# Attention stage rewritten: PSUM redivided, maxima over 1024 scores, stacking through DRAM, mixing in blocks

**Trace summary.** How to read it: one execution, slowest core, us unless ns; L and a number is a source line. 1 busy time by engine, 2 the same in 40 slices (tenths; PEclk the granted TensorE clock), 3 DMA queues, 4 the chain that set the end, 5 groups by cost and what they waited for, 6 DMA issues and landing times. The chain is left out here.

```text
span 3204.7 us, 37424 instructions
## 1 busy us (share of the span) xinstructions
PE 2773.1 (87%) x13555; PEld 1268.8 (40%) x13555; DVE 1794.9 (56%) x2682; ACT 1067.9 (33%) x1345; POOL 654.4 (20%) x363
## 2 busy tenths in 40 slices
PE   7999812999999678889989988888998886999998
PEld 6888711555555331222222223222232112444443
DVE  3655577544456445677667674677746653334434
ACT  2222211222222022555335552355525452222222
POOL 0000043000000001334324352233524352000000
PEclk9999956999999677999999999999999898999999
DMA  3112124010012220101001010010101002010010
GB/s 118 53 66 79 40 105 164 15 41 27 26 44 76 76 66 1 47 21 47 21 27 47 21 47 22 27 49 19 47 21 47 21 27 80 27 53 27 26 53 27
DMA packets 80736, 147.84 MB, mean 46 GB/s; under 512 B 15681, under 2 KB 15809, under 8 KB 80193
## 3 DMA queue, kind: packets, MB, share of 16 engines
q1 hardware_dynamic: 78560, 141.22, 14.0%
q10 hardware_dynamic: 2016, 4.52, 0.4%
HBM read 82.40 MB, written 37.88 MB: 38 GB/s over the span
## 5 line engine op out<-in xcount | busy, mean ns | idle before, releaser
L1517 ACT ACTIVATE att_probs<-att_score_ps,att_exp_scale 128x1024 f32<-128x1024 f32 x512 | 556.1, 1112 | 590.2 <-PE att_score_ps L1777 528.9
L1616 DVE TENSOR_REDUCE att_maxes<-att_aux_ps 128x1 f32<-128x512 f32 x1024 | 645.8, 681 | 182.0 <-PE att_aux_ps L1751 179.8
L1751 PE MATMUL att_aux_ps<-att_keys,att_queries 96*128 96x512 f16 x1024 | 377.5, 400 | 127.0 <-DVE att_maxes L1616 100.6
L1433 POOL TENSOR_TENSOR att_prob_sums<-att_probs 128x1024 f32<-128x1024 f32 x64 | 154.2, 2421 | 908.1 <-ACT att_probs L1517 908.1
L1777 PE MATMUL att_score_ps<-att_queries,att_keys 98*128 98x512 f16 x1024 | 311.4, 391 | 23.7 <-ACT att_probs L1517 18.2
L1438 POOL TENSOR_TENSOR att_prob_sums<-att_prob_sums,att_probs 128x1024 f32<-128x1024 f32 x128 | 307.5, 2426 | 31.1 <-ACT att_probs L1517 31.0
L1751 PEld LDWEIGHTS att_aux_ps<-att_keys,att_queries 96*128 96x128 f16 x1024 | 86.6, 97 | 554.0 <-DVE att_maxes L1616 504.5
L1792 PE MATMUL att_mix_ps<-att_probs,att_v 128*32 128x512 f32 x2048 | 280.1, 619 | 0.0
L836 POOL TENSOR_TENSOR ffn_var_eps<-ffn_moments,ffn_eps 128x4 f32<-128x4 f32 x16 | 3.2, 201 | 1007.0 <-DVE ffn_moments L940 1007.0
L973 DVE TENSOR_TENSOR ffn_hidden<-ffn_up_ps,ffn_gated 128x512 f32<-128x512 f32 x88 | 60.7, 690 | 258.9 <-ACT ffn_gated L869 258.9
L976 DVE SCALAR_TENSOR_TENSOR ffn_hidden<-ffn_up_ps,up_scale,ffn_gated 128x512 f32<-128x512 f32 x96 | 71.9, 749 | 231.9 <-ACT ffn_gated L869 231.3
(11 more groups left out here) (188 smaller groups left out, 5011.1 us busy)
## 6 DMA issues: line engine op xcount, KB each, us to landing
ffn_x_tok<-after_stage SPq DMA_DIRECT2D x16, 1024.0 KB, 8.0
att_x_tok<-after_stage SPq DMA_DIRECT2D x16, 1024.0 KB, 6.7
ternary_raw<-in_L_ffn_w SPq DMA_DIRECT2D x3, 2816.0 KB, 18.2
ret_x_t<-in_L_attn_x_T SPq DMA_DIRECT2D x8, 1024.0 KB, 7.1
ret_x_tok<-in_L_attn_x SPq DMA_DIRECT2D x8, 1024.0 KB, 5.2
after_stage<-ret_total SPq DMA_DIRECT2D x8, 1024.0 KB, 5.0
after_stage<-ffn_total SPq DMA_DIRECT2D x8, 1024.0 KB, 5.3
att_queries<-att_qk_hi SPq DMA_DIRECT2D x128, 64.0 KB, 2.0
```

What stands on the lines that cost most here:

```text
L1433: nc.gpsimd.tensor_tensor(sums, probs[:, (unit - 2) % PROBS], probs[:, unit % PROBS], ALU.add).then_inc(pooled, 1)
L1517: nc.scalar.activation(probs[:, unit % PROBS], score_ps[:, unit % 2], ACT.Exp, scale=exp_scale[:, 0:1]).then_inc(exp_made, 1)
L1616: nc.vector.tensor_reduce(maxes[:, t // HALVES, t % HALVES:t % HALVES + 1], aux_ps[:, bank], AX.X, ALU.max).then_inc(maxed, 1)
L1751: last = nc.tensor.matmul(aux_ps[:, bank], queries[0:3 * HEAD, buffer, j, qt * P:(qt + 1) * P], keys[0:3 * HEAD, buffer, j, kh * CHUNK:(kh ...
```

**Timings so far.**

| | us |
| --- | --- |
| median of the runs | 3208.34 |
| the profiled execution's span | 3204.7 |
| TensorE busy over the span | 2773.1 (87%) |
| VectorE busy | 1794.9 (56%) |
| ScalarE busy | 1067.9 (33%) |
| GpSimd busy | 654.4 (20%) |
| DMA, mean over the span | 46 GB/s |

**Task.**

```python
def lora_linear(x, W, b, Bm, Am):
    out = jnp.einsum('bld,od->blo', x, W) + b
    upd = jnp.einsum('blr,or->blo', jnp.einsum('bld,rd->blr', x, Bm), Am)
    return out + SCALING * upd
q = _split(lora_linear(x, Wq, bq, Bq, Aq))
k = _split(lora_linear(x, Wk, bk, Bk, Ak))
v = _split(lora_linear(x, Wv, bv, Bv, Av))
scores = jnp.einsum('bhqd,bhkd->bhqk', q, k) * SCALE
attn = jax.nn.softmax(scores, axis=-1)
out = jnp.einsum('bhqk,bhkd->bhqd', attn, v)
out = out.transpose(0, 2, 1, 3).reshape(B, L, H * hd)
return lora_linear(out, Wo, bo, Bo, Ao)
...
x = _layernorm(x + _L1_attn_ref(x, ...), axis=-1)
```

**Modification.** PSUM is divided anew: two banks for the second scores, each of one head and 512 columns; two pairs of banks for the maxima, so that one reduction covers 1024 keys of a row; one bank (`fill_ps`) for everything else, the softmax sums among it; and one for the mixing. Each exponential covers one head. GpSimd adds up six key tiles where it took four. Mixing is done for two key tiles at a time. The reciprocal is taken of one column of each 32x32 square of the transposed sums and spread again by a second transpose. Queries and keys are stored to DRAM and loaded back in stacked order. Projections are spread in parts over several units, and the residual is kept in `x_tok`.

```diff
-    PROBS = 4
-    POOLED = 4
+    RING = 4
+    BLOCK = 2
+    POOLED = 6
+    M_FIRST, M_UNITS = 3, 25
+    R_UNIT = 29
+    def fill_plan(b, g):
...
+        if g == 0:
+            add("v", 6, 2, 2)
+            add("v", 7, 4, 1)
...
+                for t in range(TILES):
+                    add("o", t, (5, 7, 9, 11, 13, 15, 18, 20)[t], 1 if t == 5 else 2)
+                for t in range(4):
+                    add("q", t, 22 + 2 * t, 1 if t == 3 else 2)
+        if g == 1:
+            for t in range(4):
+                add("q", t, (2, 8, 18, 23)[t], (6, 6, 5, 6)[t])
...
+        if g == 3 and is_last(b):
+            for t in range(TT):
+                add("o", t, 24 + 2 * t, 2)
+        return plan
+    def max_tiles(e):
+        bounds = [MAXES * min(max(u - M_FIRST, 0), M_UNITS) // M_UNITS for u in (e, e + 1)]
+        return range(*bounds)
-        score_ps = psum("score_ps", [P, 2, PAIR, CHUNK])
-        aux_ps = psum("aux_ps", [P, 2, CHUNK])
+        score_ps = psum("score_ps", [P, PAIR, CHUNK])
+        max_ps = psum("max_ps", [P, 2, HALVES, CHUNK])
+        fill_ps = psum("fill_ps", [P, CHUNK])
         mix_ps = psum("mix_ps", [P, CHUNK])
-        sum_ps = psum("sum_ps", [P, CHUNK])
@@ SyncE @@
+            def stack_step(n, use, parity):
+                need(sp, scored, (n - 1) * SCORES)
...
+                for pair in range(G_HEADS // PAIR):
+                    for which, target in enumerate((queries, keys)):
+                        heads = slice(PAIR * pair, PAIR * pair + PAIR)
+                        sp.dma_start(target[0:3 * HEAD, parity, heads, :],
+                                     scratch[parity][which].rearrange("j r d s -> (r d) j s")[:, heads]
+                                     ).then_inc(stacked[parity][pair], 16)
+            def store_qk(m, use, parity):
...
+                    for row, part in enumerate(parts):
+                        sp.dma_start(scratch[parity][which][:, row], part[:, which]
+                                     ).then_inc(qk_stored[parity][which], 16)
@@ ScalarE @@
-                nc.scalar.activation(probs[:, unit % PROBS], score_ps[:, unit % 2], ACT.Exp,
+                nc.scalar.activation(probs[:, kt % RING, PAIR * pair + i], score_ps[:, i], ACT.Exp,
                                      scale=exp_scale[:, 0:1]).then_inc(exp_made, 1)
@@ VectorE @@
-                    nc.vector.tensor_reduce(maxes[:, t // HALVES, t % HALVES:t % HALVES + 1], aux_ps[:, bank],
-                                            AX.X, ALU.max).then_inc(maxed, 1)
+                nc.vector.tensor_reduce(row_max[:, t:t + 1], max_ps[:, t % 2], AX.XY, ALU.max, negate=True
+                                        ).then_inc(maxed, 1)
-                nc.vector.reciprocal(recip[:, half, at], sum_ps[:, at]).then_inc(recip_made, 1)
+                dve.wait_ge(sum_ready, h + 1)
+                nc.vector.transpose(sums_turned[:], fill_ps[:]).then_inc(sum_turned, 1)
+                dve.wait_ge(sum_turned, h + 1)
+                squares = sums_turned[:].rearrange("p (a c) -> p a c", c=SQUARE)
+                nc.vector.reciprocal(recip_turned[:], squares[:, :, 0]).then_inc(recip_small, 1)
+                dve.wait_ge(recip_small, h + 1)
+                need(dve, z_made, h)
+                nc.vector.transpose(recip[:].rearrange("p (a c) -> p a c", c=SQUARE),
+                                    recip_turned[:].unsqueeze(2).to_broadcast((P, CHUNK // SQUARE, SQUARE))
+                                    ).then_inc(recip_made, 1)
@@ TensorE @@
+            def max_scores(b, g, n, t):
...
+                need(pe, maxed, n * MAXES + t - 1)
+                for kh in range(HALVES):
+                    last = nc.tensor.matmul(max_ps[:, t % 2, kh], queries[0:3 * HEAD, parity, j, qt * P:(qt + 1) * P],
+                                            keys[0:3 * HEAD, parity, j, kh * CHUNK:(kh + 1) * CHUNK],
+                                            start=True, stop=True)
+                last.then_inc(m_ready, 1)
+            def weigh(b, n, g, half, part):
+                pe.wait_ge(exp_made, n * SCORES + PAIR * (half * HALF_UNITS + 2 * BLOCK * (part + 1)))
...
+                for kt in range(BLOCK * part, BLOCK * (part + 1)):
+                    for j in range(G_HEADS):
+                        last = nc.tensor.matmul(mix_ps[j * HEAD:(j + 1) * HEAD, :],
...
+            def sum_up(n, half):
+                h = n * HALVES + half
+                for kt in range(POOLED, KEY_TILES):
+                    for j in range(G_HEADS):
+                        nc.tensor.matmul(fill_ps[j * HEAD:(j + 1) * HEAD, :], ones[:, 0:HEAD], probs[:, kt % RING, j],
+                                         start=(kt == POOLED), stop=False)
+                pe.wait_ge(pooled, (h + 1) * ADDS)
+                for j in range(G_HEADS):
+                    last = nc.tensor.matmul(fill_ps[j * HEAD:(j + 1) * HEAD, :], ones[:, 0:HEAD], prob_sums[:, j],
+                                            start=False, stop=True)
+                last.then_inc(sum_ready, 1)
+                    for e in range(UNITS):
+                        if e == R_UNIT and has_next(b, g):
+                            wait_taken(*taken)
+                            turn_maxes(n + 1)
+                            taken = (b, g, n, "r", 0)
+                        tiles = list(max_tiles(e)) if has_next(b, g) else []
+                        score(n, g, e, 0)
+                        for t in tiles[:1]:
+                            max_scores(b, g, n + 1, t)
+                        for kind, t, begin, end, ends in plan[e]:
+                            if begin == 0:
+                                wait_taken(*taken)
+                                taken = (b, g, n, kind, t)
...
+                        score(n, g, e, 1)
+                        for t in tiles[1:]:
+                            max_scores(b, g, n + 1, t)
+                        if e % (2 * BLOCK) == 0:
+                            if e > 0:
+                                part = e // (2 * BLOCK) - 1
+                                weigh(b, n, g, part // BLOCKS, part % BLOCKS)
...
+                        if e == HALF_UNITS:
+                            wait_taken(*taken)
+                            sum_up(n, 0)
+                            taken = (b, g, n, "s", 0)
```

More of the change, by code:

```diff
@@ L1226, in attention_phase, with is_last, is_first, add @@
-    NORM_UNITS = (8, 10)
+    RING = 4
+    BLOCK = 2
+    BLOCKS = KEY_TILES // BLOCK
+    POOLED = 6
+    ADDS = 2 * (POOLED - 1)
+    TILES = SEQ // P
+    LOADS = 2 * 16
+    STORES = 3 * 16
+    M_FIRST, M_UNITS = 3, 25
+    R_UNIT = 29
+    PRODUCTS = 3 * KT
+    SQUARE = 32
+    def is_last(b):
+        return isinstance(b, int) and b == BATCH - 1
+    def is_first(b):
+        return isinstance(b, int) and b == 0
+    def fill_plan(b, g):
+        plan = {e: [] for e in range(UNITS)}
+        def add(kind, t, first, units):
+            whole = TT if kind == "t" else PRODUCTS
+            for u in range(units):
+                plan[first + u].append((kind, t, whole * u // units, whole * (u + 1) // units, u == units - 1))
+        if g == 0:
+            add("v", 6, 2, 2)
+            add("v", 7, 4, 1)
+            if is_first(b):
+                for t in range(4):
+                    add("q", t, (6, 11, 18, 23)[t], 5)
+            else:
+                for t in range(TILES):
[3 more added lines that the diff above has]
+        if g == 1:
+            for t in range(4):
+                add("q", t, (2, 8, 18, 23)[t], (6, 6, 5, 6)[t])
+        if g == 2 and not is_last(b):
+            for t in range(2 * KT):
+                add("t", t, 2 + t, 1)
+            for t in range(4):
+                add("q", t, (10, 13, 18, 23)[t], (3, 3, 5, 6)[t])
+        if g == 3 and not is_last(b):
+            for t in range(4):
+                add("q", t, (2, 5, 8, 12)[t], (3, 3, 4, 4)[t])
+            for t in range(6):
+                add("v", t, 21 + 2 * t, 1 if t == 5 else 2)
+        if g == 3 and is_last(b):
+            for t in range(TT):
+                add("o", t, 24 + 2 * t, 2)
+        return plan
@@ L1266, in attention_phase @@
         mix_ps = psum("mix_ps", [P, CHUNK])
-        sum_ps = psum("sum_ps", [P, CHUNK])
+        scratch = [[nc.dram_tensor("att_%s_rows%d" % (name, parity), (G_HEADS, 3, HEAD, SEQ), F16,
+                                   kind="Internal").ap() for name in ("query", "key")] for parity in range(2)]
         constants_set, key_ones_set = sem("constants_set"), sem("key_ones_set")
@@ L1300, in over_batches, with has_next, has_previous @@
             body(BATCH - 1)
[L1302 to L1342, removed]
+        def has_next(b, g):
+            return not (is_last(b) and g == GROUPS - 1)
+        def has_previous(b, g):
+            return not (is_first(b) and g == 0)
         @block.sync
@@ L1462, in body @@
                     n = b * GROUPS + g
-                    for unit in range(UNITS):
```

(202 more changed lines are left out.)

450 lines of the change are left out of this document (159 added, 291 removed).

**Estimate beforehand.** The prediction took TensorE to bound the attention stage, where the change acts. It summed 3208 - 68 (sums) - 80 (idle time) - 25 (tail, mixing) + 20 (fill bank, scratch DMAs) = 3055 us, range 2960 to 3150.

**After the run.** Change in run time: +1.9%.

| | before | after |
| --- | --- | --- |
| median of four runs, us | 3209.11 (3207.06 to 3225.86) | 3275.0 (3273.61 to 3280.8) |
| the profiled execution's span, us | 3204.7 | 3271.9 |
| TensorE busy over the span, us | 2773.1 (87%) | 2684.1 (82%) |
| GpSimd busy, us | 654.4 (20%) | 952.4 (29%) |
| DMA, mean over the span | 46 GB/s | 53 GB/s |

The kernel is slower: the ratio of after to before is 1.0193, with a 95% interval of 1.016 to 1.0225. TensorE works 89 us less over the span, and the span is 67 us longer.

What follows compares the result with a forecast made beforehand.

Steps and rivals of the forecast that it cites:

- sums: Attention stage: softmax sums on TensorE go from five sets of matmuls per half to three, saving 68 of 168.9 us.
- half of TensorE's idle time: Attention stage: wider maxima free VectorE by about 100 us, so 80 of TensorE's 169 us idle come back.
- tail and mixing: Half of the last output tiles move from tail into attention stage, and mixing blocks switch less: 25 us saved.
- the single fill bank and the scratch DMAs: One bank instead of two for projections, and scratch DMAs due before a step's third unit: 20 us lost together.
- The third term: Last output tiles moved from the tail into the attention stage, and mixing in blocks switching less: 25 us saved.
- Reductions of 1024 scores: Attention-stage maxima on VectorE: half as many reductions of twice the width, likely 5 to 10% below 635 us.
- the reciprocals with their transposes: Softmax reciprocals: 114 us were to become some 50 us.
- The other side: TensorE stands about 1 us behind each of some 200 single fill bank uses: 3255 us; chance of slower 0.07.

**Why the prediction was wrong.**

The main cause of the outcome: queries and keys now go through DRAM, and the stores of a step (three or six of 256 KB) are issued at its very end, in SyncE's one queue, ahead of the two 8 KB rows of maxima that the next step's first scores need. TensorE stands still for these rows 12 times, 144.8 us in all, where it stood 5.5 us before. With the trip through DRAM alone undone the kernel took 3128.6 us against 3275.0, 0.974 of the time before; with the stores put back into that kernel, unread, it took 3262.3 us. With only the rows moved to ScalarE's queue it took 3223.4 us: TensorE then waited 60.2 us, instead of 11.1, for the loads that follow the stores.

- The forecast was 3055 us, as 3208 less 68 (sums), 80 (half of TensorE's idle time) and 25 (tail and mixing), plus 20 given back to the single fill bank and the scratch DMAs. The measured 3275 lies above its range of 2960 to 3150.
- The step that failed most: "scratch DMAs that must land before the third unit of a step", within 20 us. The loads were thought of, but not the stores before them, nor what stands behind these in the same queue. By the runs the trip costs 146 of the 220 us by which the forecast missed, and was to be some part of 20. The order was to be read in the changed kernel: in SyncE's program `store_qk` comes ahead of `stack_max`, and waits for the split of projections that the plan lets end, in three steps of four, at unit 27 or 28 of a step's 32. The program also stores the output ahead of both, and the normalisation it waits for moved from units 11 to 18 to units 16 to 19 and 26 to 29.
- "I let half of TensorE's idle time come back: 80 us" failed too, and the other 74 us lie mainly here. Without the DRAM trip, idle time in the stage was 1501.3 - 1262.0 = 239 us, against 215 before. Waits for the maxima fell by 30 us only (100.6 to 70.3). Of new ones, waits for exponentials rose from 18.2 to 51.5 us: an exponential now covers one head, the second scores have two banks instead of four, and TensorE waits for exponentials 137 times instead of 24. Four kinds of wait at the fill bank add 19.3 + 18.3 + 18.3 + 4.2 = 60 us, where such tiles waited 10.9 + 8.5 + 5.9 + 5.2 + 3.7 = 34 us at the two auxiliary banks. That the narrower exponential, the fewer banks of scores and the single fill bank cause these is read from the waits; no run undid them, so the cause of this part stays open.
- The largest saving of work was foreseen well. The sums were to save 68 us and saved 71 (168.9 to 97.6). The third term, 25 us for output tiles moved out of the tail and for mixing in blocks, is not shown. TensorE's busy time in the stage fell by 92 us (1363.6 to 1272.1), which is near 68 + 25 by luck: moving tiles was to shorten the tail and not this work, and the mixing took 285.6 us where it had taken 280.1 (281.6 without the DRAM trip). Reductions of 1024 scores took 606.6 us in all against 645.8, 6% less, as forecast; the reciprocals with their transposes 53.8 against 114.4 us.
- The other side was named as TensorE standing 1 us behind each of some 200 uses of the fill bank, 3255 us. The time came out near it for another reason: at the fill bank it stood some 60 us, and that did not move between 3275 and 3128.6 us.
- GpSimd, with 850 us in the stage, did not set the pace: the table of TensorE's waits has no row in which the sums wait for its additions, where the kernel before had one of 7.8 us.

**What to carry to other kernels.**

A new bulk transfer has to be followed through the program of the engine that issues it: what is issued behind it, when the engine comes to it, and who waits for that. A few KB that the bounding engine needs at the start of a step should not stand behind hundreds of KB whose inputs are finished at the step's end; issued from ScalarE, ahead of or beside the bulk, they cost 33.3 us of waits here instead of 144.8, but the bulk must also be issued early enough for whoever reads it. A sum of saved work tells what the bounding engine no longer does; whether its idle time falls as well is a second question, and here the answer was no.

**What the runs showed of the hardware that was not expected.**

Issuing takes longer behind bulk. SyncE spent 0.5 to 0.6 us on the issue of a 256 KB store in a quiet queue (0.57, 0.57 and 0.52 us from 1284.6 on). Behind the second half of the output, in the timeline at 1712 to 1722 us, it spent 0.62 us on the first store and 1.3 to 2.4 us on each of the five behind it. Why is not shown.

VectorE's instructions on SBUF alone slow down beside GpSimd's additions, which the change made more. In the timeline after, from 1699 to 1710 us:

```profile
1699.92 1.80 DVE L1636 TENSOR_TENSOR att_qk_lo<-att_qk_full,att_qk_hi 128x512 f16<-128x512 f32 x1 [2.23 <-ACT att_qk_hi L1545]
1702.78 1.71 DVE L1700 TENSOR_SCALAR att_x_tok<-att_x_tok,att_moments,att_rstd 128x512 f32<-128x512 f32 x1
1706.68 0.68 DVE L1636 TENSOR_TENSOR att_qk_lo<-att_qk_full,att_qk_hi 128x512 f16<-128x512 f32 x1
1707.28 0.54 DVE L1700 TENSOR_SCALAR att_x_tok<-att_x_tok,att_moments,att_rstd 128x512 f32<-128x512 f32 x1
```

GpSimd's additions in that stretch ran from 1698.82 to 1701.17 and from 1701.87 to 1706.70 us: the first two instructions lie beside them and take 1.80 and 1.71 us, the last two behind them and take 0.68 and 0.54. Over the stage, the 24 of 64 instructions of the first kind with no addition beside their start take 0.68 or 0.69 us, and the other 40 take 0.74 to 2.88. Over the kernel the mean of the first kind rose from 1217 to 1485 ns. The Trainium skill's page "GPSIMD Engine Reference", section "Key points", says that the two engines share SBUF interfaces, and that instructions of VectorE with two SBUF inputs, or in a two-port mode, contend with GpSimd. The trace agrees for the first kind, which reads two tensors in SBUF. The second kind reads one; it is slowed as well, and whether it runs in a two-port mode no run shows.
